# A Mamba-2 mixer and two layers of local attention on one core: preparation and norm dealt over tiles, roots spread by transposes, C with B in quarters

## The chip, the cores and the metric

One NeuronCore of one Trainium2 chip runs the whole program as one launch. The metric is device time in microseconds; the numbers are medians over runs. The engines are PE (TensorE, matrix products and transposes), DVE (VectorE), ACT (ScalarE), POOL (GpSimd) and SP (SyncE, which issues the DMAs).

## The reference

The input is x of 8 sequences of 512 tokens with 128 channels. Two blocks follow each other, each on a layer norm, each added to x. The first is a Mamba-2 mixer with 16 heads:

```python
G = jnp.einsum('bihn,bjhn->bhij', Cm, Bm)
Y = jnp.einsum('bhij,bjhc->bihc', A_ss * G, X)
gate = jnp.einsum('hoc,bthc->btho', W_gate, x) + b_gate
Yg = (gate * Y).reshape(B, T, D)
return Yg @ W_out.T + b_out
```

The second is two layers of local attention (8 heads of 64, windows of 64 tokens) and a gated feed-forward:

```python
qkv = h @ wqkv
q = l2norm(q) * qs
k = l2norm(k) * ksc
q, k = rotary_xpos(q, k)
o = local_attention(q, k, v)
x = x + o @ wo
h = shift_token(x)
h = (h - mu) / jnp.sqrt(var + 1e-05) * lg + lb
h = h @ w1 + b1
a, g = jnp.split(h, 2, axis=-1)
x = x + (a * jax.nn.gelu(g, approximate=False)) @ w2 + b2
```

## The kernel before

The program has two phases, and each engine's list of instructions is written out by Python loops. Every engine runs its list in order; semaphores (`has`, `wait_ge`, `then_inc`) tie the lists together. Nothing is reordered by a scheduler.

**The mixer** (`mixer_phase`) runs one body for each sequence s. After the projections of B and C, 8 pairs of heads follow (k = 0 to 7). For each pair PE forms the differences of the decays (`differences`, L475) and the products of C with B (`products`, L458), ACT takes the exponential (L570), DVE multiplies both (L792, `m_AG`), POOL masks (L624), and PE multiplies with X (`intra`, L344). Before the change `products` lays two products side by side in the array: the even head on rows 0 to 63 and the odd one on rows 64 to 127, each with 128 columns of weights and 128 moving ones, four chunks of tokens each. The next pair's products wait until DVE has taken the last pair's (`ag_done`). The norm of a sequence is split into steps (`norm`: sums, centring, squares, variance, and xn after POOL's `inverse_root`) that stand among the heads of another sequence. For the last sequence there are no further heads, so its steps are put between tiles of the layers: `mixer_end` calls them by a table `ends_of` with keys (layer, sequence, tile, place). A last step is `turn_second` (L306), PE's four transposes of xn (`m_xn`) into `m_I`.

**The layers** (`layers_phase`) run 2 layers x 8 sequences x 4 tiles of 128 tokens, and I name a tile (l, s, t). The loop is `over_layers`. A tile is pipelined over four steps of the loop: `now` is projected to v, k, q (L1117, each as three products of parts in fp32r), squared on ACT (L1445), multiplied by tables of cosine and sine on DVE (L1729 to L1732) and summed (L1739); POOL adds (L1544), takes the root (L1553) and multiplies (L1557), all on `f_rot`. One step later (`b1`) PE turns q and k (L1280), ACT copies them, PE forms the scores (masks L1318, L1326), DVE takes the maximum and subtracts (L1783, L1785). Then (`b2`) ACT takes the exponential (L1452), PE turns the probabilities (L1288), ACT copies them (L1475), PE multiplies with V (L1303), DVE divides (L1766, L1770); last (`b3`) PE turns the output (L1187). DVE's order in a step is: tables for k, place B, tables for q, in tile 2 the remainder of the next sequence's tokens (`rest_of_hT`, L1598, L1599), sums of squares, place A, place C, the division, and the scores.

The feed-forward of the sequence before is cut into parts (`half`) that stand at places A, B and C of tiles by the table `slots`: wo at (2, C), centre at (3, A), var at (3, B), rstd at (3, C), and so on. For var POOL takes the root of the variance over partitions (L1530). For rstd PE spreads it: four ordinary products of the broadcast column with the identity (L1146), which DVE then multiplies (L1661).

fp32r products need each weight in two parts. ACT makes the first part (`first_part_wqkv` L1356, `first_part_w1` L1362 and L1364), DVE the remainder (`rest_of_wqkv` L1575, `rest_of_w1` L1580). `first_bias` (L1609, L1610; PE's part L1096) and `tables` (L1587, L1589) belong to a layer too. Layer 0's are made within the mixer's last body, but for w1, which stands in `after(0, 0)`; all of layer 1's stand in `after(0, 1)`, ahead of tile (0, 2, 0). PE's product g0 of the first sequence (tile (0,2,0), place B) waits for both biases (`b1_done`).

## Time and profile before

| what | value |
|---|---|
| median of 3 runs | 1018.58 us (1018.29 to 1019.85) |
| the profiled execution | 1020.33 us, its span 1018.3 us |
| PE busy | 954.1 us, 94% of the span |
| DVE, ACT, POOL busy | 828.2, 702.0, 648.2 us |
| granted clock of PE, mean | 0.98 |

The span is the time between the first and the last instruction of the profile. Its rows are read so: start in us from the span's start, duration, engine, line, output<-inputs, shapes, how many are merged, and in brackets how long the engine was idle before and what ended that. An fp32 product shows as two passes in the rows (16 rows for 8 products), an fp32 transpose as one. The mixer takes the first 305 us, the layers the rest.

### The profile page before, as it was taken

The numbers are of one execution on the slowest core, as the hardware profiler recorded it, in microseconds if no ns is written. First come the engines' busy times: TensorE is split into PE (matmuls) and PEld (weight loads), VectorE is DVE, ScalarE is ACT, GpSimd is POOL, SyncE is SP. The second block draws the span as 40 slices with busy tenths as digits, with TensorE's granted clock in tenths as the row PEclk, the third lists the DMA queues.
The fourth block names the chain that finished last, engine by engine and source line by source line (L and its number), as shares of the span: only waits on it lengthen the run. The fifth ranks groups of instructions, "written<-read, shape, count | busy, mean of one in ns | idle before, by whom it ended". The sixth has DMA issues, their size and how long they took to land.

```text
span 1018.3 us, 28762 instructions
## 1 busy us (share of the span) xinstructions
PE 954.1 (94%) x11010; PEld 706.5 (69%) x11010; DVE 828.2 (81%) x1621; ACT 702.0 (69%) x1238; POOL 648.2 (64%) x509
## 2 busy tenths in 40 slices
PE   5999999999987699999999999999999999999987
PEld 2766666766666477777777776877877777777765
DVE  3578878877788778888888889888888888888863
ACT  4687688678764458676686776867767678676663
POOL 1434643553457776787787787877878778787730
PEclk9799999999997899999999999999999999999999
DMA  3400000000003011010010101001101111011000
GB/s 112 133 5 6 2 6 5 5 4 6 9 20 96 17 23 27 18 32 18 23 28 17 33 18 28 23 22 28 28 16 42 30 24 38 18 43 28 23 17 21
DMA packets 21026, 27.82 MB, mean 27 GB/s; under 512 B 3292, under 2 KB 13084, under 8 KB 20508
## 3 DMA queue, kind: packets, MB, share of 16 engines
q1 hardware_dynamic: 20892, 25.98, 10.0%
q8 instruction: 90, 1.47, 0.6%
q14 instruction: 44, 0.36, 0.1%
HBM read 8.18 MB, written 2.10 MB: 10 GB/s over the span
## 4 chain that ended last, share of the span: by engine, by line
PE 56%; POOL 14%; DVE 11%; issue 10%; ACT 7%; DMA 1%; SPq 0%; POOLq 0%; DVEq 0%; ACTq 0%
PE f_bank L1117 13%; PE m_G L458 6%; POOL f_ssq L1553 5%; PE f_bank L1303 5%; PE f_bank L1160 4%; PE f_bank L1326 4%; POOL f_rot L1557 4%; PE m_Y L344 3%; POOL f_rot L1544 3%; DVE f_hT_rest L1599 3%; PE f_bank L1288 2%; DVE f_ssq L1739 2%; ACT m_CT L556 2%; PE f_bank L1280 2%; PE m_diff L475 2%
## 5 line engine op out<-in xcount | busy, mean ns | idle before, releaser
L1544 POOL TENSOR_TENSOR f_rot<-f_rot,f_by_sin 128x512 f32<-128x512 f32 x128 | 169.6, 1329 | 115.5 <-DVE f_by_sin L1732 115.5
L624 POOL TENSOR_SCALAR_AFFINE_SELECT m_AG<-m_AG 128x512 f32<-128x512 f32 x128 | 97.4, 785 | 147.2 <-DVE m_AG L792 146.4
L1553 POOL TENSOR_TENSOR f_ssq<-f_ssq,half_neg 128x16 f32<-128x16 f32 x64 | 187.6, 2931 | 5.3
L1557 POOL TENSOR_TENSOR f_rot<-f_rot,f_ssq 128x1024 f32<-128x1024 f32 x64 | 121.9, 1905 | 10.0 <-POOL f_ssq L1553 1.3
L792 DVE TENSOR_TENSOR m_AG<-m_G,m_decay 128x512 f32<-128x512 f32 x128 | 82.5, 686 | 39.0 <-PE m_G L458 36.8
L1783 DVE TENSOR_REDUCE f_top<-f_bank 128x4 f32<-128x512 f32 x128 | 87.8, 686 | 24.8 <-PE f_bank L1326 24.8
L1729 DVE TENSOR_TENSOR f_rot<-f_bank,f_cos 128x512 f32<-128x512 f32 x128 | 87.6, 684 | 18.7 <-ACT f_sq L1445 18.7
L1445 ACT ACTIVATE f_sq<-f_bank 128x512 f32<-128x512 f32 x128 | 76.1, 594 | 36.0 <-PE f_bank L1117 29.1
L1458 ACT ACTIVATE f_V_here<-f_bank 128x512 f32<-128x512 f32 x64 | 38.4, 600 | 87.9 <-PE f_bank L1117 87.9
L1117 PE MATMUL f_bank<-f_wqkv_first,f_hT_first 128*128 128x512 f32 x192 | 94.9, 494 | 0.0
L1785 DVE TENSOR_TENSOR f_less<-f_bank,f_top 128x512 f32<-128x512 f32 x128 | 88.5, 692 | 4.4
L570 ACT ACTIVATE m_decay<-m_diff 128x512 f32<-128x512 f32 x128 | 69.3, 594 | 28.9 <-PE m_diff L475 28.8
L1117 PE MATMUL f_bank<-f_h2n_part,f_w1s_part 128*128 128x512 f32 (+3 forms) x306 | 84.3, 404 | 3.8 <-DVE f_b1s L1610 1.9
L1303 PEld LDWEIGHTS f_bank<-f_V_prev,f_PT 128*64 128x64 f32 x1024 | 65.9, 140 | 29.4 <-issue 27.2
L1452 ACT ACTIVATE f_probs<-f_less 128x512 f32<-128x512 f32 x128 | 80.4, 628 | 7.0 <-DVE f_less L1785 6.1
L458 PE MATMUL m_G<-m_CT,m_BT 64*128 64x128 f32 x1024 | 76.2, 289 | 7.5 <-DVE m_AG L792 5.5
L1739 DVE TENSOR_REDUCE f_ssq<-f_sq 128x8 f32<-128x512 f32 x128 | 81.5, 680 | 0.5
L458 PEld LDWEIGHTS m_G<-m_CT,m_BT 64*128 64x128 f32 x1024 | 64.5, 191 | 24.7 <-issue 23.9
L1475 ACT ACTIVATE f_PT<-f_bank 128x512 f32<-128x512 f32 x128 | 78.1, 611 | 3.1 <-PE f_bank L1288 1.9
L1280 PE MATMUL f_bank<-const,f_rot 128*128 128x128 f32 x512 | 69.6, 280 | 9.5 <-POOL f_rot L1557 9.4
L1303 PE MATMUL f_bank<-f_V_prev,f_PT 128*64 128x65 f32 x1024 | 75.1, 227 | 2.3 <-ACT f_PT L1475 1.9
L1117 PE MATMUL f_bank<-f_wqkv_first,f_hT_rest 128*128 128x512 f32 x192 | 76.3, 397 | 0.0
(171 smaller groups left out, 2440.1 us busy)
## 6 DMA issues: line engine op xcount, KB each, us to landing
f_V_prev<-f_V_here SPq DMA_DIRECT2D x112, 130.0 KB, 2.3
f_w<-wf SPq DMA_DIRECT2D x2, 1557.0 KB, 7.3
X<-x SPq DMA_DIRECT2D x8, 256.0 KB, 2.9
out<-X SPq DMA_DIRECT2D x7, 256.0 KB, 2.6
m_w_whole<-wm SPq DMA_DIRECT2D x1, 1096.0 KB, 6.8
m_of_i<-m_cum_parts SPq DMA_DIRECT2D x48, 8.0 KB
m_of_j<-m_cum_parts SPq DMA_DIRECT2D x48, 8.0 KB
const<-consts SPq DMA_DIRECT2D x1, 720.0 KB, 4.3
```

The source lines that it names most:

```text
L458: mm = pe.matmul(psG[e][:, cols], BT[r, p, cols], CT[r, p, cols], start=True, stop=True)
L624: pool.affine_select(ag, ag, pattern=[[0, NT], [1, P]], compare_op=ALU.is_ge, fill=0.0, base=0, channel_multiplier=-1).then_inc(causal_don ...
L1117: mm = pe.matmul(out, stationary(a), moving(b), start=(i == 0), stop=(i == 2))
L1280: mm = pe.transpose(bank[:, p * P:(p + 1) * P], rot[:, u % 2, at:at + P], ident)
L1303: mm = pe.matmul(psV[e][r, p * (DH + 1):(p + 1) * (DH + 1)], PT[:, e * 4 + p, r], V[:, u, 2 * p + e, :], start=True, stop=True)
L1544: pool.tensor_tensor(rot[:, u % 2, part], rot[:, u % 2, part], by_sin[:, part], ALU.add).then_inc(rot_done[0], 1)
L1553: pool.tensor_tensor(rnorm[:, :], ssq_c[:, :], half_neg[:, :], ALU.pow).then_inc(rnorm_done[0], 1)
L1557: pool.tensor_tensor(heads, heads, rnorm[:, :].unsqueeze(2).broadcast_to([P, 2 * HEADS, DH]), ALU.mult).then_inc(unit_done[0], 1)
L1729: dve.tensor_tensor(c, x, cos_t[G[0]][:, u, i, :].unsqueeze(1).broadcast_to([P, HEADS, DH]), ALU.mult)
L1739: dve.tensor_reduce(ssq[:, i * HEADS:(i + 1) * HEADS], sq[:, i, :].rearrange("p (h d) -> p h d", d=DH), AX.X, ALU.add).then_inc(ssq_done[0 ...
L1783: dve.tensor_reduce(top[:, h], scores, AX.X, ALU.max).then_inc(top_done[0], 1)
L1785: dve.tensor_tensor(less[:, h, :], scores, top[:, h].unsqueeze(2).broadcast_to([P, 4, P]), ALU.subtract).then_inc(less_done[0], 1)
```

## The change

- `mixer_phase`, `products`: the weights (B) of each product are split in two halves of 64 columns, h = 0 and 1, whose outputs go to partitions 0 to 63 and 64 to 127 of the bank. A pair has 16 products of 64 x 64 instead of 8 of 64 x 128, in the order h outside, e inside; the last four of a pair count up `g_full` instead of the last two.
- `rstd`: the four products become transposes of the broadcast column.
- ACT and DVE get `prepare(l, s)`, called in tile 2 of each sequence. On ACT it stands between places B and C, on DVE between A and C. Layer 1's preparation is dealt over sequences 2 to 7 (ACT from 1), one piece each. What stays in `after(0, 1)` is `first_bias`. The remainder of w1 of layer 0 goes from the end of (0, 0, 3) to the end of (0, 1, 2).
- The norm's last steps move: on DVE sums, squares, variance and xn go behind the scores of tiles (0,0,1), (0,0,2), (0,0,3), (0,1,0) (a new place, "end"); on POOL the root goes from (0,0,3) to (0,1,0); on PE the transposes go from (0,1,0) to (0,1,1).

```diff
--- before.py
+++ after.py
@@ -167,7 +167,7 @@
     bc_done, gate_full, gate_done = counted("bc_done", 2 * PAIRS), counted("gate_full", 1), counted("gate_done", 1)
     start_done, fade_done = counted("start_done", 1), counted("fade_done", 1)
     diff_full, decay_done = counted("diff_full", MH), counted("decay_done", MH)
-    g_full, ag_done, y_full = counted("g_full", MH), counted("ag_done", MH), counted("y_full", MH)
+    g_full, ag_done, y_full = counted("g_full", 2 * MH), counted("ag_done", MH), counted("y_full", MH)
     causal_done = counted("causal_done", MH)
     bt_done, xf_done, delta_done = counted("bt_done", 6), counted("xf_done", 1), counted("delta_done", 3)
     state_done, i_full, mix_done = counted("state_done", 3), counted("i_full", 1), counted("mix_done", 3)
@@ -453,11 +453,14 @@
                     has(pe, ag_done, s, 2 * k)
                 for c in range(NT):
                     cols = slice(c * P, (c + 1) * P)
-                    for e in range(2):
-                        r, p = slice(NS * e, NS * e + NS), ORDER[2 * k + e] // 2
-                        mm = pe.matmul(psG[e][:, cols], BT[r, p, cols], CT[r, p, cols], start=True, stop=True)
-                        if c == NT - 1:
-                            mm.then_inc(g_full[1], 1)
+                    for h in range(2):
+                        of = slice(c * P + 64 * h, c * P + 64 * h + 64)
+                        for e in range(2):
+                            r, p = slice(NS * e, NS * e + NS), ORDER[2 * k + e] // 2
+                            mm = pe.matmul(psG[e][64 * h:64 * h + 64, cols], BT[r, p, of], CT[r, p, cols], start=True,
+                                           stop=True)
+                            if c == NT - 1:
+                                mm.then_inc(g_full[1], 1)
 
             def differences(k):
 
@@ -786,7 +789,7 @@
                 norm(1, s - 1, 0)
             for k in range(MH // 2):
                 for h in (2 * k, 2 * k + 1):
-                    has(dve, g_full, s, 2 * k + 2)
+                    has(dve, g_full, s, 4 * k + 4)
                     has(dve, decay_done, s, h + 1)
                     has(dve, y_full, s, HQ * (h // HQ - 1))
                     dve.tensor_tensor(AG[:, h % (2 * HQ), :], psG[h % 2][:, :], decay[:, h % 4, :],
@@ -1143,8 +1146,7 @@
 
                 has(pe, rstd_done, G)
                 for t in range(first, end):
-                    mm = pe.matmul(bank[:, t * P:(t + 1) * P], rstd[:, t:t + 1].broadcast_to([P, P]), ident,
-                                   start=True, stop=True)
+                    mm = pe.transpose(bank[:, t * P:(t + 1) * P], rstd[:, t:t + 1].broadcast_to([P, P]), ident)
             elif name == "out":
 
                 if G[0] < DEPTH - 1:
@@ -1360,6 +1362,8 @@
                 act.wait_ge(w1s_done, 3 * l)
 
             act.activation(w1s[:, :], w[l][:, F_1:F_1 + 2 * HID], ACT.Copy, scale=vec[:, l, 6:7]).then_inc(w1s_done, 1)
+
+        def split_w1(l):
             act.wait_ge(w1s_done, l * 3 + 1)
             act.activation(w1s_parts[0][:, l, :], w1s[:, :], ACT.Copy).then_inc(w1s_done, 1)
 
@@ -1380,14 +1384,20 @@
 
         early = {2: early_tokens, 3: lambda: early_weights(0), 4: lambda: early_weights(1), 5: early_masks}
 
-        def after(l, s):
-            if (l, s) == (0, 0):
-                first_part_w1(0)
-            elif s == 1 and l + 1 < DEPTH:
-                act.wait_ge(w_loaded, 16 * (DEPTH - 1))
-                for n in range(3):
-                    first_part_wqkv(l + 1, n)
-                first_part_w1(l + 1)
+        def prepare(l, s):
+
+            if l == 0:
+                if s == 0:
+                    first_part_w1(0)
+                elif s == 1:
+                    split_w1(0)
+                elif s < 5:
+                    act.wait_ge(w_loaded, 16 * (DEPTH - 1))
+                    first_part_wqkv(1, s - 2)
+                elif s == 5:
+                    first_part_w1(1)
+                elif s == 6:
+                    split_w1(1)
 
         def half(name, G):
             cols = tokens_in(G)
@@ -1431,7 +1441,7 @@
                 half(name, B)
 
         def main():
-            over_layers(act, tile, after)
+            over_layers(act, tile)
             finish()
 
         def tile(l, s, t):
@@ -1497,6 +1507,8 @@
                     has(act, q_full, seq_back(l, s, 1), NT)
                 tokens_of(seq_back(l, s, -1), 1 - odd)
             f_slot(l, s, t, "B", half)
+            if t == 2:
+                prepare(l, s)
             f_slot(l, s, t, "C", half)
             mixer_end(act_end, l, s, t, "C")
 
@@ -1580,9 +1592,9 @@
             dve.tensor_tensor(w1s_parts[1][:, l, :], w1s[:, :], w1s_parts[0][:, l, :].bitcast(F32),
                               ALU.subtract).then_inc(w1s_done, 1)
 
-        def tables(l):
-
-            for i in range(2):
+        def tables(l, of=(0, 1)):
+
+            for i in of:
                 scale = scales[:, l, i:i + 1, :].broadcast_to([P, NT, DH])
                 dve.tensor_tensor(cos_t[l][:, :, i, :], tab[:, 2 * i, :, :], scale, ALU.mult).then_inc(tab_done, 1)
                 for a, b in ((0, 32), (32, 0)):
@@ -1632,14 +1644,18 @@
                 dve.memset(part, 0.0).then_inc(cleared, 1)
 
         def after(l, s):
-            if (l, s) == (0, 0):
-                rest_of_w1(0)
-            elif s == 1 and l + 1 < DEPTH:
-                for n in range(3):
-                    rest_of_wqkv(l + 1, n)
-                rest_of_w1(l + 1)
+            if s == 1 and l + 1 < DEPTH:
                 first_bias(l + 1)
-                tables(l + 1)
+
+        def prepare(l, s):
+
+            if l == 0:
+                if s in (2, 6):
+                    tables(1, (0 if s == 2 else 1,))
+                elif 2 < s < 6:
+                    rest_of_wqkv(1, s - 3)
+                elif s == 7:
+                    rest_of_w1(1)
 
         def x_of(G):
             s, a, b = taken(G)
@@ -1755,6 +1771,8 @@
                 sums_of_squares(1, 1)
                 sums_of_squares(0, 2)
             f_slot(l, s, t, "A", half)
+            if t == 2:
+                prepare(l, s)
             f_slot(l, s, t, "C", half)
             mixer_end(dve_end, l, s, t, "C")
             if b2:
@@ -1784,6 +1802,9 @@
                     has(dve, top_done, G, 2 * u + e + 1)
                     dve.tensor_tensor(less[:, h, :], scores, top[:, h].unsqueeze(2).broadcast_to([P, 4, P]),
                                       ALU.subtract).then_inc(less_done[0], 1)
+            mixer_end(dve_end, l, s, t, "end")
+            if (l, s, t) == (0, 1, 2):
+                rest_of_w1(0)
 
         return early, main, dve_end
 
@@ -1825,7 +1846,7 @@
         def _(pe):
             early, main, ends_of = layers["tensor"](pe)
             ends = mixer["tensor"](pe, early)
-            ends_of |= {(0, 0, 0, "C"): ends["quarter"], (0, 0, 1, "B"): ends["out"], (0, 1, 0, "C"): ends["turn"]}
+            ends_of |= {(0, 0, 0, "C"): ends["quarter"], (0, 0, 1, "B"): ends["out"], (0, 1, 1, "C"): ends["turn"]}
             main()
 
         @block.scalar
@@ -1839,15 +1860,15 @@
         def _(pool):
             early, main, ends_of = layers["gpsimd"](pool)
             ends = mixer["gpsimd"](pool, early)
-            ends_of |= {(0, 0, 3, "B"): ends["norm"]}
+            ends_of |= {(0, 1, 0, "B"): ends["norm"]}
             main()
 
         @block.vector
         def _(dve):
             early, main, ends_of = layers["vector"](dve)
             ends = mixer["vector"](dve, early)
-            ends_of |= {(0, 0, 0, "C"): ends["combine"], (0, 0, 1, "B"): ends["out"], (0, 0, 1, "C"): ends["sums"],
-                        (0, 0, 2, "B"): ends["squares"], (0, 0, 3, "B"): ends["variance"], (0, 1, 0, "C"): ends["norm"]}
+            ends_of |= {(0, 0, 0, "C"): ends["combine"], (0, 0, 1, "B"): ends["out"], (0, 0, 1, "end"): ends["sums"],
+                        (0, 0, 2, "end"): ends["squares"], (0, 0, 3, "end"): ends["variance"], (0, 1, 0, "end"): ends["norm"]}
             main()
```

DVE, from the end of tile (0,0,1) to the sums of squares of (0,0,2), before. L656 and L658 are the norm's sums, L663 and L706 its centring and squares, L1783 and L1785 the scores of the tile.

```order
L656 TENSOR_REDUCE norm_ends<-X 128x4
L658 TENSOR_SCALAR norm_ends<-norm_ends 128x4
L1783 TENSOR_REDUCE f_top<-f_bank 128x4
L1785 TENSOR_TENSOR f_less<-f_bank,f_top 128x512
L1783 TENSOR_REDUCE f_top<-f_bank 128x4
L1785 TENSOR_TENSOR f_less<-f_bank,f_top 128x512
L1729 TENSOR_TENSOR f_rot<-f_bank,f_cos 128x512
L1731 TENSOR_TENSOR f_by_sin<-f_bank,f_sin 128x8x32
L1732 TENSOR_TENSOR f_by_sin<-f_bank,f_sin 128x8x32
L663 TENSOR_TENSOR m_centred<-X,norm_ends 128x512
L706 TENSOR_TENSOR m_csq<-m_centred 128x512
L1729 TENSOR_TENSOR f_rot<-f_bank,f_cos 128x512
```

The same stretch now, to tile (0,0,2)'s scores and the norm behind them:

```order
L1801 TENSOR_REDUCE f_top<-f_bank 128x4
L1803 TENSOR_TENSOR f_less<-f_bank,f_top 128x512
L659 TENSOR_REDUCE norm_ends<-X 128x4
L661 TENSOR_SCALAR norm_ends<-norm_ends 128x4
...
L1610 TENSOR_TENSOR f_hT_rest<-XT,f_hT_first 64x512
L1611 TENSOR_TENSOR f_hT_rest<-XT,f_hT_first 64x511
L1755 TENSOR_REDUCE f_ssq<-f_sq 128x8 x2
...
L1801 TENSOR_REDUCE f_top<-f_bank 128x4
L1803 TENSOR_TENSOR f_less<-f_bank,f_top 128x512
L666 TENSOR_TENSOR m_centred<-X,norm_ends 128x512
L709 TENSOR_TENSOR m_csq<-m_centred 128x512
```

The sums went behind the scores of (0,0,1); centring and squares went from between the tables of k and q of (0,0,2) behind its scores.

POOL in tile (0,0,3) and the tile after it, before (L1544 adds, L1550 to L1557 are bound, root and product; L607 is the norm's inverse root):

```order
L1544 TENSOR_TENSOR f_rot<-f_rot,f_by_sin 128x512 x2
L607 TENSOR_TENSOR norm_ends<-norm_ends,half_neg 128x4
L1550 TENSOR_SCALAR f_ssq<-f_ssq 128x16
L1553 TENSOR_TENSOR f_ssq<-f_ssq,half_neg 128x16
L1557 TENSOR_TENSOR f_rot<-f_rot,f_ssq 128x1024
L1544 TENSOR_TENSOR f_rot<-f_rot,f_by_sin 128x512 x2
```

and now (L1556, L1562 to L1569, L610):

```order
L1556 TENSOR_TENSOR f_rot<-f_rot,f_by_sin 128x512 x2
L1562 TENSOR_SCALAR f_ssq<-f_ssq 128x16
L1565 TENSOR_TENSOR f_ssq<-f_ssq,half_neg 128x16
L1569 TENSOR_TENSOR f_rot<-f_rot,f_ssq 128x1024
L1556 TENSOR_TENSOR f_rot<-f_rot,f_by_sin 128x512 x2
L610 TENSOR_TENSOR norm_ends<-norm_ends,half_neg 128x4
L1562 TENSOR_SCALAR f_ssq<-f_ssq 128x16
L1565 TENSOR_TENSOR f_ssq<-f_ssq,half_neg 128x16
L1569 TENSOR_TENSOR f_rot<-f_rot,f_ssq 128x1024
```

The inverse root went from ahead of the bound, root and product of (0,0,3) to ahead of those of (0,1,0).

DVE in tile 2 of sequence 2, now (L1610, L1611 are the remainder of the tokens, L1755 the sums of squares, L1688 adds y, L1670 adds wo, L1784 and L1788 divide):

```order
L1610 TENSOR_TENSOR f_hT_rest<-XT,f_hT_first 64x512
L1611 TENSOR_TENSOR f_hT_rest<-XT,f_hT_first 64x511
L1755 TENSOR_REDUCE f_ssq<-f_sq 128x8 x2
L1688 SCALAR_TENSOR_TENSOR XT<-f_bank,f_vec,XT 128x512
L1599 TENSOR_TENSOR f_cos<-f_tab,f_scales 128x4x64
L1601 TENSOR_TENSOR f_sin<-f_tab,f_scales 128x4x32 x2
L1670 TENSOR_TENSOR XT<-f_bank,XT 128x512
L1784 RECIPROCAL f_rden<-f_bank 128x4 x2
L1788 TENSOR_TENSOR f_o_tok<-f_bank,f_rden 128x4x64 x2
```

A set of tables (L1599, L1601) stands between the two additions; before, the addition of wo followed that of y at once. In sequences 3 to 5 a remainder of wqkv stands there, in 6 the other tables, in 7 the remainder of w1.

## Rows read from the trace of the kernel before

**Rows 1.** The page, part 1: busy us of each engine (share of the span) xinstructions.
```profile
PE 954.1 (94%) x11010; PEld 706.5 (69%) x11010; DVE 828.2 (81%) x1621; ACT 702.0 (69%) x1238; POOL 648.2 (64%) x509
```

**Rows 2.** Busy time by stretches: us, each engine's busy (xcount), PEclk, DMA share, GB/s.
```profile
331.50:374.70 43.20, 30.85 (x329) 25.64 (x326) 33.90 (x71) 23.55 (x43) 32.23 (x22) 0.84 0.10 23
374.70:420.50 45.80, 43.03 (x452) 32.24 (x451) 40.13 (x87) 33.02 (x59) 31.90 (x22) 1.00 0.09 22
503.30:544.60 41.30, 40.69 (x439) 30.83 (x438) 36.33 (x74) 29.69 (x53) 31.81 (x22) 1.00 0.11 25
793.10:834.90 41.80, 41.19 (x443) 31.29 (x443) 36.90 (x76) 29.78 (x53) 31.89 (x22) 1.00 0.13 31
```

**Rows 3.** Timeline of PE, layer 0: start, us, line, shapes, xcount [idle before <-releaser].
```profile
340.07 1.97 PE L1280 MATMUL f_bank<-const,f_rot 128*128 128x128 f32 x8 [3.96 <-POOL f_rot L1557]
...
355.09 1.09 PE L306 MATMUL m_I<-const,m_xn 128*128 128x128 f32 x4 [3.83 <-DVE m_xn L675]
...
360.32 0.54 PE L1117 MATMUL f_bank<-f_wqkv_first,f_hT_first 128*128 128x512 f32 x1
...
363.00 1.04 PE L1280 MATMUL f_bank<-const,f_rot 128*128 128x128 f32 x8
```

**Rows 4.** Timeline of DVE, tile (0,0,2).
```profile
327.29 0.68 DVE L663 TENSOR_TENSOR m_centred<-X,norm_ends 128x512 f32<-128x512 f32 x1
328.01 1.64 DVE L706 TENSOR_TENSOR m_csq<-m_centred 128x512 f32<-128x512 f32 x1
```

**Rows 5.** Timeline of POOL, tiles (0,0,3) and (0,1,0).
```profile
342.67 1.02 POOL L607 TENSOR_TENSOR norm_ends<-norm_ends,half_neg 128x4 f32<-128x4 f32 x1
...
358.22 1.90 POOL L1557 TENSOR_TENSOR f_rot<-f_rot,f_ssq 128x1024 f32<-128x1024 f32 x1
```

**Rows 6.** Timeline of ACT, tile (0,1,0).
```profile
352.35 0.64 ACT L1475 ACTIVATE f_PT<-f_bank 128x512 f32<-128x512 f32 x1
```

**Rows 7.** Timelines of PE (the first two) and DVE, end of sequence 1.
```profile
390.38 1.36 PE L1096 MATMUL f_bank<-f_vec,f_w 128*128 128x1 f32 x12
...
396.27 0.94 PE L1117 MATMUL f_bank<-f_h2n_part,f_w1s_part 128*128 128x512 f32 x3 [1.94 <-DVE f_b1s L1610]
...
393.33 1.89 DVE L1575 TENSOR_TENSOR f_wqkv_rest<-f_w,f_wqkv_first 128x512 fp32r<-128x512 f32 x3
...
395.13 0.86 DVE L1580 TENSOR_TENSOR f_w1s_part<-f_w1s,f_w1s_part 128x682 fp32r<-128x682 f32 x1
...
396.38 0.48 DVE L1589 TENSOR_TENSOR f_sin<-f_tab,f_scales 128x128 f32<-128x128 f32 x2
```

**Rows 8.** Who waited for whom, whole span: us, times, longest.
```profile
ACT f_h2T L1342 <- DVE XT L1654: 50.2, 16, 3.3
```

**Rows 9.** Groups of PE's instructions, shapes apart: xcount | busy us, mean ns.
```profile
L1187 PE MATMUL f_bank<-const,f_o_tok 128*128 128x128 f32 x256 | 38.5, 273 | 1.6 <-DVE f_o_tok L1770 1.6
...
L1146 PE MATMUL f_bank<-const,f_rstd 128*128 128x128 f32 x128 | 18.1, 283 | 3.4 <-POOL f_rstd L1530 3.4
```

**Rows 10.** Timelines of PE's weight loads and POOL, tile 0 of layers 0 and 1.
```profile
521.72 1.03 PEld L1280 LDWEIGHTS f_bank<-const,f_rot 128*128 128x128 f32 x8
...
519.74 1.91 POOL L1557 TENSOR_TENSOR f_rot<-f_rot,f_ssq 128x1024 f32<-128x1024 f32 x1
...
811.98 1.03 PEld L1280 LDWEIGHTS f_bank<-const,f_rot 128*128 128x128 f32 x8
...
809.56 1.91 POOL L1557 TENSOR_TENSOR f_rot<-f_rot,f_ssq 128x1024 f32<-128x1024 f32 x1
```

**Rows 11.** Timelines of PE and DVE: C with B, and the scores.
```profile
178.69 1.16 PE L458 MATMUL m_G<-m_CT,m_BT 64*128 64x128 f32 x16 [0.56 <-DVE m_AG L792]
...
179.89 1.29 DVE L792 TENSOR_TENSOR m_AG<-m_G,m_decay 128x512 f32<-128x512 f32 x2 [0.56 <-PE m_G L458]
...
507.51 1.04 PE L1326 MATMUL f_bank<-f_kT,f_qT 64*64 64x128 f32 x32
...
508.78 0.69 DVE L1783 TENSOR_REDUCE f_top<-f_bank 128x4 f32<-128x512 f32 x1 [0.40 <-PE f_bank L1326]
```

## The prediction

> **What bounds the kernel now.** I read the page first, then busy time by stretches, then the timelines of PE, DVE, ACT and POOL side by side at four places. PE is busy 94% of the span [rows 1]; what counts is where it isn't. In layer 0 a sequence (four tiles) takes 41.3 us and PE works 40.69 of them [rows 2]. Two stretches are worse. The one that spans the last tiles of sequence 0 and the first of sequence 1 takes 43.2 us with 30.85 us of PE work, at a clock of 0.84; the next takes 45.8 [rows 2]. So about 2 + 4.5 us over a full period stand there, and since the first of these sequences has no feed-forward yet, more could go.
>
> Why, in the first stretch: PE waits 3.96 us for POOL's rotated q and k of tile (0,0,2), and 3.83 us for the last sequence's second norm (m_xn), in tile (0,1,0) [rows 3]. Both times it comes back slow: eight transposes take 1.97 us at 340.07 and 1.04 us at 363.00. I name tiles (layer, sequence, tile) as the code does.
>
> **1. The norm dealt to other tiles.** On DVE the centring and the squares (0.68 + 1.64, start to start 2.3 us [rows 4]) stood ahead of tile (0,0,2)'s sums of squares; now they stand behind its scores. The sums of the norm (a reduction of the form of f_top's, 0.69 us [rows 11], and a short product) move ahead of that tile's tables, where DVE has to wait for ACT's squares anyway. I count 0.3 us of them. So POOL starts its root about 2.0 us earlier, and PE's 3.96 us wait shrinks by that. In tile (0,0,3) DVE is back where it was: the squares now run there. But POOL's inverse root (1.02 us [rows 5]) no longer stands ahead of that tile's rotation, and the variance is out of its way too, so q and k of (0,0,3) are ready some 1.4 us earlier. In tile (0,1,0) PE no longer waits for the norm. The next thing it needs there is ACT's second copy of the transposed probabilities, which ended at 352.35 + 0.64 = 353.0 [rows 6] and moves some 2 us forward with its inputs. After it PE has half of the products with V, the masks and the scores, some 1.8 us at full clock. Tile (0,1,1) then starts at about 353.0 - 2.0 + 1.8 = 352.8 instead of 360.32 [rows 3], 7.5 us earlier.
>
> That isn't kept. What is late next is POOL: its product for (0,1,0) ended at 358.22 + 1.90 = 360.1 [rows 5]. It gains 1.4 us from the tile before and 1.3 from the w1 remainder (0.86 us [rows 7]) that no longer precedes the tables and from the shorter DVE queue, and it loses the root's 1.02, which is now in this tile: about 358.5. PE reaches its transposes 2.7 us after the tile's start, at 355.5, and waits 3 us: 358.5 instead of 363.00, 4.5 us earlier. After such a wait the rows show half clock; the same eight transposes cost 0.9 us more, and the products behind them lose as well. I take **-4.0 us** for this part; the ends are -2.0 (all that follows until the next tile at half clock) and -5.5 (the clock stays up).
>
> **2. The preparation of layer 1.** Before, it stood in one lump after sequence 1. There, DVE's three remainders of wqkv (1.89 us) and one of w1 (0.86) stood ahead of first_bias, for whose result PE waited 1.94 us; the tables (0.48 and its likes) followed, and delayed the banks of the next products [rows 7]. Now only first_bias is left. Its own products on PE (1.36 us, some 1.2 to the next block [rows 7]) stay. The remainder of w1 of layer 0 (0.86) is added behind the scores of tile (0,1,2), where 0.5 us of DVE's waits take some of it in and the root of the feed-forward's norm passes the rest, some 0.4, to PE. So the period becomes 41.3 + 1.2 + 0.4 = 42.9 instead of 45.8: **-2.8 us** (ends -2.0 and -4.0).
>
> On ACT the dealt pieces cost nothing. They stand ahead of the copy into h2T, and ACT waits there for DVE's addition, 50.2 us in 16 times [rows 8], so over 3 us a time against pieces of under 0.9. If that cover went, h2T would be late by the piece.
>
> On DVE six pieces now stand in tile 2 of sequences 2 to 7, each between the addition of y and that of wo. A wqkv remainder is 1.89 / 3 = 0.63, w1's is 0.86, a set of tables 0.4 + 0.48 = 0.8 or so [rows 7]. Behind them DVE waits 0.40 us for the scores [rows 11], so 0.2 to 0.4 us of each goes on to the tables of tile 3, to POOL, and to the q and k that PE turns in the next tile 0. That is the narrow place of layer 0: POOL ends there at 519.74 + 1.91 = 521.65, and PE's load starts at 521.72 [rows 10]. Six pieces cost 3 x 0.2 + 3 x 0.35 = 1.7 us.
>
> **3. The roots spread by transposes.** The four products that spread rstd over partitions take 18.1 / 64 = 0.283 us each; a transpose of the same size takes 38.5 / 256 = 0.150 [rows 9]. Four of them give PE back 0.5 us a sequence. In layer 0 that ends at the narrow place just named: POOL's chain doesn't depend on it, and 0.2 us at most is kept (the load then is no longer hidden under the product before it). In layer 1 PE also turns the output (its period is 41.8 us [rows 2]), so it comes later than POOL: 811.98 against 809.56 + 1.91 = 811.47 [rows 10], and the 0.5 fits. So: ten periods of layer 0 at -0.2 = -2.0, six of layer 1 at -0.47 = -2.8, two halves at the end, -0.3. With the +1.7 above: **-3.4**, of which I take -3.0, since two of the ten overlap the stretches of parts 1 and 2. Ends: -1 (nothing in layer 0, pieces at full size) and -5.
>
> **4. C with B by quarters.** Before, two products of 64 rows by 128 columns share the array; now four of 64 by 64 with the same 128 moving columns. The scores are of just this form: their block takes 1.04 us against 1.16 [rows 11]. But their first weights load beneath the masks' products; here they don't, so I take 0.07 of the 0.12. And DVE starts 1.27 us after the scores' start, 1.20 after the start of C with B [rows 11]: the scores release by four increments, the old products by two, the new ones by four. The Trainium skill, TensorE: Matmul & The Clock Gate (section The cost: per-tile semaphore tail), has each increment add about 26 ns to the tail; by that the two more cost 0.05 us wherever DVE waits, and the sum of this part would be -8 x (5 x 0.07 - 2 x 0.05) = -2.0. The rows say 0.07, and that with the load not in it. In a sequence of the mixer, five of the eight blocks are followed by PE's own work (gain 0.07 each) and two, those of pairs 1 and 2, stand in a handshake: the next block waits until DVE has taken this one (loss about 0.06 each); one is off the path behind ACT. That is 0.35 - 0.12 = 0.2 for each of 8 sequences, less in the last: **-1.5 us**. Ends: 7 x 0.12 x 8 = -6.7, and +1 if only the tail is left.
>
> **Sum**: -4.0 - 2.8 - 3.0 - 1.5 = -11.3 us. The profiled execution took 1020.33 us (span 1018.3), so 1009.0; it stands 1.75 us over the median of 1018.58, and for the median I forecast **1007.3 us**.
>
> **The rivals.**
> A. The wait moves. PE, freed from the norm, waits for POOL in (0,1,1), at half clock through its products and into the next tile. For it: POOL is the next to end [rows 5], and both waits of over 3.8 us left PE slow [rows 3]. Against: DVE and POOL themselves run 2 us ahead. Part 1 gives 2 and part 3 gives 1.5: -7.8, 1010.8 us.
> B. The quarters give the whole 0.12 us in all 7 blocks that are followed. For it: the block of the scores [rows 11]. Against: DVE's later start. -6.5 instead of -1.5: 1002.3 us.
> C. Slower. The quarters of one half don't run side by side. Then 32 passes go in pairs, and a block takes 1.16 us more; with 7 of 8 blocks on the path that is 7 x 8 x 1.16 = 65 us on top of the other parts' -9.8, 1074 us; it decides from 0.2 us a block on. The scores' block speaks against it; but there one product's neighbours are two columns halves of one row half, here two row halves, in turn. The Trainium skill, TensorEngine Tiling (Array Packing), section Key Properties, lets different tiles run in parallel but has a change of tiling mode drain the array; C with B lies between blocks of other forms before as after, so I count no further drain.
> D. DVE's pieces hit harder than they give: each passes whole to PE (6 x 0.8 = 5 us), and transposes give nothing in layer 0. Then parts 2 and 3 give 2: about 1011.
>
> **How the numbers follow.** My forecast (1004.5 to 1010) gets 0.55, A 0.15, B 0.15, D 0.11, C 0.04. The time is that of the forecast. A range from **1002.5 to 1011.5** takes in A and D and half of B. A measurement tells 0.2% (2 us) from no change: faster 0.94, same 0.02, slower 0.04.
>
> **What would show it.** In the profile after: no wait for m_xn in (0,1,0); PE's longest wait early in layer 0 is for POOL's rotation in (0,1,1), 2 to 3.5 us. The stretch from one hT_rest to the next falls from 45.8 to about 43 at sequence 1 to 2. Full periods of layer 0 stay within 0.3 us of 41.4, those of layer 1 fall from 41.8 [rows 2] to 41.3. Spreading takes 0.6 us for four. C with B takes about 1.1 us a block, DVE starts 1.25 us after it, and each sequence of the mixer gets 0.2 us shorter. The forecast is wrong if the mixer gains over 0.5 us a sequence (B) or loses, if layer 1 doesn't fall (part 3), or if POOL's wait in (0,1,1) exceeds 4 us (A).

## The result and the profile after

| kernel | median us (range, runs) | ratio to the kernel before, 95% interval |
|---|---|---|
| before | 1019.22 (1018.29 to 1022.59, 4) | 1 |
| changed | 1010.13 (1009.22 to 1011.52, 4) | 0.9906 [0.988, 0.9932] |

The change is faster by 9.1 us; I forecast 11.3. The profiled execution took 1011.52 us with a span of 1009.5, so profile against profile it is 8.8 us. The page's first part:

```profile
PE 943.3 (93%) x11970; PEld 690.5 (68%) x11970; DVE 829.7 (82%) x1621; ACT 702.2 (70%) x1238; POOL 648.2 (64%) x509
```

PE works 10.8 us less than in [rows 1]. Busy time by stretches of the changed kernel (columns as in [rows 2], between the same landmarks, DVE's hT_rest):

```profile
329.20:371.30 42.10, 33.61 (x381) 27.32 (x382) 35.94 (x72) 24.43 (x46) 32.35 (x22) 0.92 0.10 24
371.30:414.20 42.90, 40.20 (x445) 31.11 (x444) 37.83 (x76) 29.31 (x52) 31.82 (x22) 1.00 0.10 24
...
497.00:538.40 41.40, 40.53 (x436) 30.38 (x435) 36.97 (x77) 30.42 (x55) 31.93 (x22) 1.00 0.10 24
786.40:827.80 41.40, 40.80 (x439) 30.81 (x439) 36.95 (x76) 29.79 (x53) 31.95 (x22) 1.00 0.13 31
```

The four stretches were 43.20, 45.80, 41.30 and 41.80 [rows 2]. Now the timeline of PE, the last product of the mixer (L324) and all waits for POOL of 0.8 us and more up to the first spreading of rstd (L1149):

```profile
313.64 1.16 PE L324 MATMUL m_I<-m_w_rest,m_y_gated 128*128 128x128 f32 x8 [1.30 <-DVE m_y_gated L699]
317.52 1.54 PE L1282 MATMUL f_bank<-const,f_rot 128*128 128x128 f32 x8 [2.72 <-POOL f_rot L1569]
...
338.13 1.67 PE L1282 MATMUL f_bank<-const,f_rot 128*128 128x128 f32 x8 [4.13 <-POOL f_rot L1569]
...
347.89 1.09 PE L1282 MATMUL f_bank<-const,f_rot 128*128 128x128 f32 x8 [0.89 <-POOL f_rot L1569]
...
358.42 1.49 PE L1282 MATMUL f_bank<-const,f_rot 128*128 128x128 f32 x8 [2.64 <-POOL f_rot L1569]
...
384.21 0.62 PE L1149 MATMUL f_bank<-const,f_rstd 128*128 128x128 f32 x4 [2.32 <-POOL f_rstd L1542]
```

The wait for m_xn [rows 3] is gone, and in its place stand a wait of 2.64 us for POOL, as forecast, and one of 2.32 us for the root of the feed-forward's norm, which I had not forecast. The kernel before had these ends:

```profile
313.42 0.82 PE L324 MATMUL m_I<-m_w_rest,m_y_gated 128*128 128x128 f32 x5 [1.22 <-DVE m_y_gated L696]
...
387.02 1.13 PE L1146 MATMUL f_bank<-const,f_rstd 128*128 128x128 f32 x8 [0.22 <-POOL f_rstd L1530]
```

From the one to the other I call **the first stretch**: 387.02 - 313.42 = 73.60 us before, 384.21 - 313.64 = 70.57 after. The 8.8 us are then 3.0 there, 6.0 behind it (1018.3 - 387.02 = 631.3 against 1009.5 - 384.21 = 625.3), and -0.2 ahead of it. The mixer is faster, but at the end of it this execution lost 0.66 us that the one before did not (292.28 to 313.64 us against 292.72 to 313.42, at a granted clock of 0.92 against 1.00). Such chance is large here: executions of one kernel lie 1 to 7 us apart, with a mean granted clock between 0.976 and 0.993. So a difference of less than some 3 us between two variants can't be told from their times alone, and each experiment is read by its times and by stretches of its trace.

Where the first stretch lost time: DVE and POOL in tile (0,0,2), and at the end of (0,1,2) (timelines of DVE, then POOL, twice):

```profile
335.63 0.68 DVE L666 TENSOR_TENSOR m_centred<-X,norm_ends 128x512 f32<-128x512 f32 x1
336.35 2.27 DVE L709 TENSOR_TENSOR m_csq<-m_centred 128x512 f32<-128x512 f32 x1
...
335.79 2.29 POOL L1569 TENSOR_TENSOR f_rot<-f_rot,f_ssq 128x1024 f32<-128x1024 f32 x1
...
378.29 2.19 DVE L1592 TENSOR_TENSOR f_w1s_part<-f_w1s,f_w1s_part 128x682 fp32r<-128x682 f32 x1
...
377.85 1.91 POOL L1569 TENSOR_TENSOR f_rot<-f_rot,f_ssq 128x1024 f32<-128x1024 f32 x1
...
383.05 1.02 POOL L1542 TENSOR_TENSOR f_rstd<-f_var_eps,half_neg 128x4 f32<-128x4 f32 x1
```

The remainder of w1 took 0.86 us before [rows 7]; it now takes 2.19. POOL's product, which began just ahead of it, ends at 377.85 + 1.91 = 379.76, and the remainder ends 0.72 us after that: of its 0.86 us of work it had done next to nothing until POOL was through. The squares took 1.64 us [rows 4] and now take 2.27: they begin while POOL is in its product and end 0.54 us after it (335.79 + 2.29 = 338.08, 336.35 + 2.27 = 338.62). The product itself takes 2.29 instead of 1.90 [rows 5], since it began while DVE was in the centring. The Trainium skill, SBUF — State Buffer, section Who interferes with whom, has a DVE instruction with two inputs in SBUF contend with a GpSimd instruction that reads SBUF, the later one blocked until the first is done; the trace agrees, with 0.86 us turned into 2.19.

### The profile page after: what moved, and what is told of

It is laid out like the page before. It is cut to its first block, busy times and chain, and to the rows that moved or that the text cites. A ratio compares the mean times of both kernels' runs of the same rounds, so it can differ in the third digit from the quotient of the medians.

```text
span 1009.5 us, 30682 instructions
## 1 busy us (share of the span) xinstructions
PE 943.3 (93%) x11970; PEld 690.5 (68%) x11970; DVE 829.7 (82%) x1621; ACT 702.2 (70%) x1238; POOL 648.2 (64%) x509
## 4 chain that ended last, share of the span: by engine, by line
PE 51%; POOL 19%; issue 10%; DVE 10%; ACT 8%; DMA 1%; SPq 0%; POOLq 0%; DVEq 0%; ACTq 0%
PE f_bank L1120 12%; POOL f_ssq L1565 8%; PE m_G L460 6%; POOL f_rot L1569 5%; PE f_bank L1162 4%; PE f_bank L1305 4%; POOL f_rot L1556 3%; PE f_bank L1328 3%; PE m_Y L344 3%; DVE f_hT_rest L1611 2%; PE f_bank L1290 2%; ACT m_CT L559 2%; DVE f_ssq L1755 2%; PE f_bank L1282 2%; PE m_diff L478 2%
## 5 line engine op out<-in xcount | busy, mean ns | idle before, releaser
L1556 POOL TENSOR_TENSOR f_rot<-f_rot,f_by_sin 128x512 f32<-128x512 f32 x128 | 169.3, 1327 | 106.8 <-DVE f_by_sin L1748 106.8
L1569 POOL TENSOR_TENSOR f_rot<-f_rot,f_ssq 128x1024 f32<-128x1024 f32 x64 | 122.5, 1914 | 10.0 <-POOL f_ssq L1565 1.3
L1755 DVE TENSOR_REDUCE f_ssq<-f_sq 128x8 f32<-128x512 f32 x128 | 81.4, 677 | 0.5
L460 PE MATMUL m_G<-m_CT,m_BT 64*64 64x128 f32 x2048 | 72.1, 279 | 8.9 <-DVE m_AG L795 8.2
L1290 PE MATMUL f_bank<-const,f_probs 128*128 128x128 f32 x512 | 72.4, 280 | 6.9 <-ACT f_probs L1462 6.9
L1120 PE MATMUL f_bank<-f_wqkv_rest,f_hT_first 128*128 128x512 f32 x192 | 76.0, 396 | 0.0
```

The costliest lines, as they stand in the source:

```text
L460: mm = pe.matmul(psG[e][64 * h:64 * h + 64, cols], BT[r, p, of], CT[r, p, cols], start=True, stop=True)
L1120: mm = pe.matmul(out, stationary(a), moving(b), start=(i == 0), stop=(i == 2))
L1290: mm = pe.transpose(psS[e][:, p * P:(p + 1) * P], probs[:, e * 4 + p, :], ident)
L1556: pool.tensor_tensor(rot[:, u % 2, part], rot[:, u % 2, part], by_sin[:, part], ALU.add).then_inc(rot_done[0], 1)
L1569: pool.tensor_tensor(heads, heads, rnorm[:, :].unsqueeze(2).broadcast_to([P, 2 * HEADS, DH]), ALU.mult).then_inc(unit_done[0], 1)
L1755: dve.tensor_reduce(ssq[:, i * HEADS:(i + 1) * HEADS], sq[:, i, :].rearrange("p (h d) -> p h d", d=DH), AX.X, ALU.add).then_inc(ssq_done[0 ...
```

## The experiments

**Each part undone alone** in the changed kernel, on one chip (kernel before: 1018.99 us).

Norm: the tables of places as before (the lines are PE's, POOL's and DVE's).

```diff
-(0, 1, 1, "C"): ends["turn"]
+(0, 1, 0, "C"): ends["turn"]
-(0, 1, 0, "B"): ends["norm"]
+(0, 0, 3, "B"): ends["norm"]
-(0, 0, 1, "end"): ends["sums"], (0, 0, 2, "end"): ends["squares"], (0, 0, 3, "end"): ends["variance"], (0, 1, 0, "end"): ends["norm"]
+(0, 0, 1, "C"): ends["sums"], (0, 0, 2, "B"): ends["squares"], (0, 0, 3, "B"): ends["variance"], (0, 1, 0, "C"): ends["norm"]
```

> The changed kernel with part 1 alone undone: the norm of the mixer's last sequence stands again in the tiles where it stood before (sums ahead of the score work in tile (0,0,1), squares in (0,0,2), variance and POOL's inverse root in (0,0,3), turn and norm in (0,1,0)). Everything else stays changed. My theory (part 1 gives 4.0 us of the 9.1 measured): about 1014.1 us, ratio to the kernel before 0.995; PE's wait of about 3.8 us for m_xn in tile (0,1,0) is back, and the wait of 2.64 us for POOL in (0,1,1) is gone. Rival A (the wait only moves, part 1 gives 2 us): 1012.1 us, ratio 0.993. If the gain came from the other parts alone: 1010.1 us, ratio 0.991.

Measured: 1009.82 us (1007.40 to 1014.82), ratio 0.990 [0.9875, 0.9926]: undoing part 1 costs nothing that can be measured. My theory expected 4 us, a ratio of 0.995, and falls. Timeline of PE in its profile:

```profile
315.91 1.16 PE L324 MATMUL m_I<-m_w_rest,m_y_gated 128*128 128x128 f32 x8 [1.28 <-DVE m_y_gated L699]
...
355.84 0.63 PE L306 MATMUL m_I<-const,m_xn 128*128 128x128 f32 x4 [3.02 <-DVE m_xn L678]
...
387.96 0.62 PE L1149 MATMUL f_bank<-const,f_rstd 128*128 128x128 f32 x4 [1.21 <-POOL f_rstd L1542]
```

The first stretch is 72.05 us, 1.5 longer, and the wait for m_xn is back. But the wait for rstd at its end is 1.21 us, not 2.32; the remainder of w1 falls beside less of POOL's product there and takes 1.06 us.

Preparation: `prepare` out, `after` in, as before (DVE's lines; ACT's pieces go back in the same way).

```diff
-            if t == 2:
-                prepare(l, s)
...
-            if (l, s, t) == (0, 1, 2):
-                rest_of_w1(0)
...
+            if (l, s) == (0, 0):
+                rest_of_w1(0)
+            elif s == 1 and l + 1 < DEPTH:
+                for n in range(3):
+                    rest_of_wqkv(l + 1, n)
+                rest_of_w1(l + 1)
+                first_bias(l + 1)
+                tables(l + 1)
```

> The changed kernel with part 2 alone undone: layer 1's preparation in one lump after sequence 1, w1 of layer 0 after sequence 0, no pieces in the tiles. My theory (the lump costs 2.8 us more, the six DVE pieces cost 1.7 us that are saved): 1010.1 + 1.1 = 1011.2 us, ratio 0.992; the stretch at sequence 1 to 2 is about 45.7 us again and the six periods with pieces fall from 41.35 to 41.49 us to about 41.15, the level of the two after them. Rival D (pieces pass whole to PE, 5 us): the undone kernel would be faster, 1008 us. Rival that pieces cost nothing and the transposes give nothing in layer 0: those periods stay at 41.4, 1013 us, ratio 0.994.

Measured: 1011.16 us, ratio 0.991 [0.9888, 0.9933]. That is the time I expected, but the interval takes in the changed kernel's 0.9906 and the 1008 us of rival D (0.989), and ends just short of the other's 0.994. So the trace has to decide. Busy time of this kernel by stretches, the first full one and the one of the lump:

```profile
326.40:368.80 42.40, 33.19 (x380) 27.37 (x381) 36.48 (x73) 24.84 (x46) 32.09 (x22) 0.92 0.10 24
368.80:414.10 45.30, 42.37 (x445) 32.71 (x444) 40.36 (x86) 32.12 (x57) 31.89 (x22) 0.96 0.10 22
```

The stretch of the lump is 45.3 us, where I expected 45.7. But the first stretch (from L324 to L1149) is only 68.90 us (310.92 to 379.82), with a wait for rstd of 0.22: with the remainder of w1 back at its old place it is 1.7 us shorter than in the changed kernel. One instruction of DVE that comes once a sequence, over seven sequences (the instructions of one line, x7; behind the durations in ns stand the first and the last start in us), in the changed kernel and then in this one:

```profile
L1611 DVE TENSOR_TENSOR f_hT_rest<-XT,f_hT_first x7: 1666/1668/1674, 414.2 to 662.7; 64x511 fp32r<-64x511 f32 x7
```

```profile
L1605 DVE TENSOR_TENSOR f_hT_rest<-XT,f_hT_first x7: 1665/1667/1668, 414.1 to 661.0; 64x511 fp32r<-64x511 f32 x7
```

Six periods take 248.5 us with the pieces and 246.9 without: the six pieces cost 1.6 us, as I had it (1.7), and neither rival's price (5 us, or nothing) fits.

Roots: `pe.transpose(...)` in L1149 back to `pe.matmul(..., start=True, stop=True)`.

> The changed kernel with part 3's spreading undone: rstd is spread over partitions by ordinary products again; the DVE pieces stay. My theory (0.2 us a period in layer 0, 0.47 in layer 1, 0.3 at the end): 1010.1 + 4.7 = 1014.8 us, ratio 0.9956; layer 0's periods with pieces 41.6 to 41.7, layer 1's 41.8. Rival D's half (transposes give nothing in layer 0): periods of layer 0 unchanged at 41.35 to 41.49, only layer 1 and the end grow: 1010.1 + 3.1 = 1013.2 us, ratio 0.994 or less.

Measured: 1014.34 us (9 runs), ratio 0.9951 [0.9933, 0.9968]: 4.2 us, against my 4.7 and the rival's 3.1. It is slower than the changed kernel clear of the noise, but the times don't part the two theories. The same line in layer 0:

```profile
L1612 DVE TENSOR_TENSOR f_hT_rest<-XT,f_hT_first x7: 1662/1668/1669, 414.0 to 663.5; 64x511 fp32r<-64x511 f32 x7
L1612 DVE TENSOR_TENSOR f_hT_rest<-XT,f_hT_first x4: 1661/1669/1670, 746.1 to 871.3; 64x511 fp32r<-64x511 f32 x4
```

In layer 0 six periods take 249.5 us instead of 248.5, 0.17 each, where the rival had none. In layer 1 (the second row) one takes 125.2 / 3 = 41.73 against (910.3 - 745.0) / 4 = 41.33 in the changed kernel, whose row is:

```profile
L1611 DVE TENSOR_TENSOR f_hT_rest<-XT,f_hT_first x5: 1667/1668/1670, 745.0 to 910.3; 64x511 fp32r<-64x511 f32 x5
```

Quarters: two products of 64 x 128 and two increments, as before.

```diff
-for h in range(2):
-    of = slice(c * P + 64 * h, c * P + 64 * h + 64)
...
+for e in range(2):
+    mm = pe.matmul(psG[e][:, cols], BT[r, p, cols], CT[r, p, cols], start=True, stop=True)
```

> The changed kernel with part 4 alone undone: C with B by two products of 64 rows by 128 columns a tile, releases by two increments. My theory after the trace (0.27 us a sequence of the mixer, where I forecast 0.2): 1010.1 + 2.2 = 1012.3 us, ratio 0.993; the mixer's plain sequences take 35.62 us again instead of 35.35. Rival (the profiled runs only differ in how they started, and the mixer gives nothing over a whole run): 1010.1 us, ratio 0.991. Rival B (the full 0.12 us in every block): 1016 us and more.

Measured: 1012.52 us, ratio 0.9922 [0.9899, 0.9945]. By the medians that is 2.4 us, by the ratios 1.6; the interval takes in the rival's 0.991 (the mixer gives nothing), which the traces decide. Timelines of PE and DVE in one sequence of the mixer, the changed kernel and then this one:

```profile
176.37 1.10 PE L460 MATMUL m_G<-m_CT,m_BT 64*64 64x128 f32 x32 [0.21 <-DVE m_AG L795]
179.03 1.10 PE L460 MATMUL m_G<-m_CT,m_BT 64*64 64x128 f32 x32 [0.64 <-DVE m_AG L795]
181.68 1.10 PE L460 MATMUL m_G<-m_CT,m_BT 64*64 64x128 f32 x32 [0.20 <-DVE m_AG L795]
185.08 1.10 PE L460 MATMUL m_G<-m_CT,m_BT 64*64 64x128 f32 x32
187.87 1.10 PE L460 MATMUL m_G<-m_CT,m_BT 64*64 64x128 f32 x32
...
177.59 1.29 DVE L795 TENSOR_TENSOR m_AG<-m_G,m_decay 128x512 f32<-128x512 f32 x2 [0.65 <-PE m_G L460]
```

```profile
176.57 1.16 PE L458 MATMUL m_G<-m_CT,m_BT 64*128 64x128 f32 x16
179.21 1.16 PE L458 MATMUL m_G<-m_CT,m_BT 64*128 64x128 f32 x16 [0.57 <-DVE m_AG L792]
181.86 1.16 PE L458 MATMUL m_G<-m_CT,m_BT 64*128 64x128 f32 x16
185.31 1.16 PE L458 MATMUL m_G<-m_CT,m_BT 64*128 64x128 f32 x16
188.16 1.16 PE L458 MATMUL m_G<-m_CT,m_BT 64*128 64x128 f32 x16
...
177.78 1.29 DVE L792 TENSOR_TENSOR m_AG<-m_G,m_decay 128x512 f32<-128x512 f32 x2 [0.64 <-PE m_G L458]
```

A block that PE's own work follows is 0.06 us nearer to the next with quarters (2.79 against 2.85). In the handshake (the first three starts) the distances are 2.66 and 2.65 against 2.64 and 2.65: no gain, and no loss to speak of. A quiet sequence of the mixer takes 35.35 us in the profiles with quarters and 35.61 here, as in the kernel before.

**The same kernel again, and part 1 from the other side** (kernel before: 1019.65 us).

> The changed kernel once more, as it is, beside the three others on one chip: how far its median and its profile repeat. Both theories on part 1: 1010.1 us again, ratio 0.991, within 1.5 us. In its profile, if stretches of the layers' first tiles repeat: last mixer exponential to the third hT_rest 133.6 us; if the windows of half clock fall by chance: up to 1.5 us away from that.

Measured: 1009.05 us, ratio 0.9894 [0.9873, 0.9914]. The first stretch is 70.52 us (309.20 to 379.72), so it repeats to 0.05 (and in the four other profiles with the norm and the remainder at the same places it is 70.36 to 70.68). What follows doesn't: busy time of this kernel in the 20 us around the wait for rstd, the first execution and then this one:

```profile
372.00:392.00 20.00, 17.64 (x215) 14.01 (x213) 18.59 (x38) 10.95 (x21) 14.03 (x10) 1.00 0.08 19
```

```profile
372.00:392.00 20.00, 17.62 (x161) 14.35 (x160) 16.61 (x33) 12.33 (x24) 14.46 (x11) 0.91 0.09 21
```

In the second the granted clock fell from 2.4 to 1.2 GHz for a part of the window (0.91 on average), and the stretch that was 42.90 us took 44.50. In the six profiles with a wait of 2.31 to 2.33 us there (these two, quarters undone, roots undone, and two below) the clock of these 20 us was 0.91 five times. In the five profiles with the dealt preparation and 1.21 us or less there (norm undone and four below) it was 1.00 each time. With the preparation undone PE waits 0.22 us for rstd and soon after, at 389.01, 2.33 us for the biases; in the 8 us from 387.82 on its clock is 0.83 and then 0.74. The stretch of 42.90 us is 44.5 in four of the five executions whose clock fell at rstd, and 45.1 in the fifth, which had the roots undone.

Part 1 alone in the kernel before (the tables of places of the first diff, the other way round, with DVE's call at the new place "end"):

> The kernel before with part 1 alone: the norm's steps stand in the tiles of the changed kernel, all else is as before. My forecast gave part 1 4.0 us: 1015 us, ratio 0.996. The theory since part 1 was undone alone (the wait moves to POOL in tile (0,1,1) and to the root of the feed-forward's norm, so it gives 0 to 1.5 us): 1017.5 to 1019 us, ratio 0.9985 to 1.000.

Measured: 1015.86 us (9 runs), ratio 0.9961 [0.9946, 0.9976], 3.8 us faster. Here my forecast of part 1 is right, and the theory that it gives nothing is wrong. Timeline of PE:

```profile
312.55 1.16 PE L324 MATMUL m_I<-m_w_rest,m_y_gated 128*128 128x128 f32 x8 [1.22 <-DVE m_y_gated L696]
...
382.74 1.13 PE L1146 MATMUL f_bank<-const,f_rstd 128*128 128x128 f32 x8 [0.22 <-POOL f_rstd L1530]
```

The first stretch is 70.19 us, 3.4 less than before, and PE waits 0.22 us for rstd, for no remainder of w1 stands there. So part 1 and the remainder's new place act on each other.

The remainder of w1 moved ahead of the addition of wo in the same tile:

```diff
-            if (l, s, t) == (0, 1, 2):
-                rest_of_w1(0)
...
+                if s == 1:
+                    rest_of_w1(0)
```

> The changed kernel with one step moved: DVE's remainder of w1 of layer 0 stands in tile (0,1,2) ahead of the addition of wo, not behind the scores. In the changed kernel it takes 2.19 us beside POOL's product of 1024 columns, and 1.06 us with that product nearly over (part 1 undone). Theory (both engines work from SBUF at once and DVE is held up): 0.9 us or less beside POOL's power, PE's wait for rstd falls from 2.32 to about 1.1, 1.2 us faster than the changed kernel, about 1009 us, ratio 0.990. Rival (the wait for rstd comes from POOL's own queue): the wait stays at 2.3 us and the time at 1010.1 us.

Measured: 1007.72 us, ratio 0.9877 [0.9856, 0.9899], 1.3 us under the changed kernel beside it, which is within the noise. Timeline of DVE, and busy time by stretches:

```profile
370.15 0.86 DVE L1592 TENSOR_TENSOR f_w1s_part<-f_w1s,f_w1s_part 128x682 fp32r<-128x682 f32 x1
```

```profile
367.30:408.90 41.60, 40.54 (x445) 31.12 (x444) 36.57 (x77) 29.28 (x52) 32.31 (x22) 1.00 0.10 24
```

The remainder takes 0.86 us, the wait for rstd is 0.68 instead of 2.33, the first stretch is 69.15 (309.73 to 378.88), and the clock behind it is 1.00. The trace bears the theory out. The stretch that was 42.90 us, or 44.50 where the clock fell, is 41.60 now, hardly more than a plain period of 41.4.

The rest of the norm one tile later (lines of PE and ACT, of POOL, of DVE), with a place "A" at the start of POOL's tile and "B" on ACT:

```diff
-(0, 1, 1, "C"): ends["turn"]
+(0, 1, 2, "B"): ends["turn"]
-(0, 1, 0, "B"): ends["norm"]
+(0, 1, 1, "A"): ends["norm"]
-(0, 0, 3, "end"): ends["variance"], (0, 1, 0, "end"): ends["norm"]
+(0, 1, 0, "end"): ends["variance"], (0, 1, 1, "C"): ends["norm"]
```

> The changed kernel with the rest of the norm one tile later: DVE's variance behind the scores of tile (0,1,0), POOL's root at the start of (0,1,1), DVE's norm in (0,1,1) where DVE waits 2.88 us for the products with V, its turn on PE and ACT's copy in (0,1,2). Theory (POOL's root, 1.02 us, and DVE's variance, 0.84 us, stand in the chain whose end PE waits 2.64 us for in (0,1,1)): the wait falls to about 0.8 us, the stretch from PE's transposes at 338.1 to the next wait is 1.9 us shorter, about 1008.2 us, ratio 0.989. Rival (what is gained there is waited for again at rstd in (0,1,2), as when part 1 was undone): 1010 us, with a wait for rstd of over 3 us.

Measured: 1005.73 us (1003.42 to 1010.47), ratio 0.9857 [0.9833, 0.9881], 3.3 us under the changed kernel beside it, more than the 1.9 expected; the profiled execution is the slowest of the five. Timeline of PE:

```profile
338.42 1.97 PE L1282 MATMUL f_bank<-const,f_rot 128*128 128x128 f32 x8 [4.30 <-POOL f_rot L1571]
...
357.08 1.09 PE L1282 MATMUL f_bank<-const,f_rot 128*128 128x128 f32 x8 [1.03 <-POOL f_rot L1571]
...
381.93 0.62 PE L1149 MATMUL f_bank<-const,f_rstd 128*128 128x128 f32 x4 [1.00 <-POOL f_rstd L1543]
```

From the transposes of (0,0,2) to those of (0,1,0) it takes 357.08 - 338.42 = 18.66 us against 358.42 - 338.13 = 20.29 in the changed kernel, and PE waits 1.03 us, not 2.64. So POOL's root and DVE's variance did stand in the chain. The first stretch is 68.16 us, and the remainder of w1, whose place is the same, takes 0.86: the earlier chain brought it out of POOL's product.

**Three more on one chip** (kernel before: 1018.37 us). Half the increments in the quarters: `if c == NT - 1 and h:`, and DVE waits for two.

> The changed kernel with half the increments: only the quarters of the lower row half (the last two of a block) increment the semaphore that DVE waits for, so DVE is released by two increments again. In the changed kernel DVE starts 1.22 us after the block's start (176.37 to 177.59, pair 1), with part 4 undone 1.21 (176.57 to 177.78), though the block itself is 1.10 instead of 1.16 us long. Theory (each increment more delays the release, 0.03 us a piece from these rows): DVE starts about 1.15 us after, the pairs in the handshake (176.37 to 179.03 to 181.68, 2.66 and 2.65 us apart) get 0.06 us shorter each, and a plain sequence of the mixer falls from 35.35 to 35.2 us: about 1008.5 us, ratio 0.989. Rival (the start is set by the array's own drain, not by the increments): 1.22 us and 35.35 us stay, 1009 to 1010 us.

```profile
175.15 1.10 PE L460 MATMUL m_G<-m_CT,m_BT 64*64 64x128 f32 x32 [0.16 <-DVE m_AG L795]
177.77 1.10 PE L460 MATMUL m_G<-m_CT,m_BT 64*64 64x128 f32 x32 [0.60 <-DVE m_AG L795]
...
176.33 1.29 DVE L795 TENSOR_TENSOR m_AG<-m_G,m_decay 128x512 f32<-128x512 f32 x2 [0.62 <-PE m_G L460]
```

Measured: 1010.28 us, ratio 0.9913 [0.9888, 0.9938]: no difference that can be told from the time. In the timelines of PE and DVE above, DVE starts 1.18 us after the block instead of 1.22, and the handshake takes 2.62 us instead of 2.66. Two increments cost 0.04 us, somewhat over half of what I expected of them, and a quiet sequence of the mixer takes 35.28 us instead of 35.35, half of the gain that I expected. The Trainium skill, TensorE: Matmul & The Clock Gate, section The cost: per-tile semaphore tail, has some 26 ns for each, by which an estimate for two is 0.05 us; the trace, with 0.04, nearly agrees.

The centring and the squares in tile (0,0,2) at "C", ahead of the score work, instead of "end":

> The changed kernel with the norm's centring and squares moved within tile (0,0,2) from behind the scores to ahead of the score work. There POOL is in its power of 16 columns; behind the scores it is in its product of 1024. Theory (two-operand work from SBUF on both engines at once costs both): squares 1.64 us instead of 2.27, POOL's product 1.91 instead of 2.29, PE's transposes at the wait of 4.1 us start 0.4 us earlier; the score work is 2.3 us later, which delays ACT's exponentials but ends no later than before; together 0.5 us faster than the changed kernel, 1009 us, ratio 0.990. Rival (the later probabilities come to the front): PE waits for f_probs or f_PT by 1 us or more more than before after its transposes, 1010.5 us or slower.

Measured: 1009.09 us, ratio 0.9902 [0.988, 0.9923], the time of the changed kernel. Timelines of DVE and POOL:

```profile
329.71 0.69 DVE L709 TENSOR_TENSOR m_csq<-m_centred 128x512 f32<-128x512 f32 x1
...
329.26 0.52 POOL L1562 TENSOR_SCALAR f_ssq<-f_ssq 128x16 f32<-128x16 f32 x1 [2.05 <-DVE f_ssq L1755]
329.87 3.32 POOL L1565 TENSOR_TENSOR f_ssq<-f_ssq,half_neg 128x16 f32<-128x16 f32 x1
```

The squares take 0.69 us where nothing holds them. But now POOL's clamp takes 0.52 us and its power 3.32, against 0.25 and 2.93 elsewhere, and this power stands in the chain for which PE waits. The first stretch is 70.68 us (310.11 to 380.79), no better. POOL's product takes 1.90 us again instead of 2.29, but clamp and power give back 0.27 + 0.39 = 0.66. Neither theory named this; the gain of 0.5 us isn't there.

All three moves at once:

> The changed kernel with three steps moved at once: the rest of the norm one tile later, the remainder of w1 ahead of the addition of wo, the squares ahead of the score work of tile (0,0,2). The late norm alone was 1005.73 us (3.3 us under the changed kernel on the same chip), and in it the remainder took 0.86 us already where it stands, so the second step has little left to give. Theory: 1005 us, ratio 0.985; PE's waits of 4.3, 0.6, 1.0, 1.3 and 1.0 us in these tiles fall to 4.0, 0, 1.0, 1.3 and 0.7 or so. Rival (the remainder's step adds its full 1.3 us again): 1003.5 us, ratio 0.984. Rival (the squares ahead of the score work cost what they save): 1006 to 1007 us.

Measured: 1005.29 us (1004.88 to 1007.19), ratio 0.9868 [0.9844, 0.9891], as the first theory said. The first stretch is 68.02 us (310.24 to 378.26). It can't be told from the late norm alone. All five of its executions lie under all eight of the changed kernel (1008.36 to 1011.52, on other chips), and four of the late norm's five do; the fifth is 1010.47.

**Norm undone and the remainder moved, both** (kernel before: 1018.76 us).

> The changed kernel with part 1 undone and the remainder of w1 ahead of the addition of wo, both at once. It asks why part 1 gave 3.8 us alone in the kernel before (ratio 0.9961) and nothing when it was undone in the changed kernel (0.990 against 0.989 to 0.991). Theory (the two steps interact: where the norm is dealt, the remainder lies beside POOL's product and takes 2.19 us, with PE waiting 2.32 us for rstd; where it is not, 1.06 and 1.21): moving the remainder gives 0.2 to 0.5 us here against 1.3 us in the changed kernel, so about 1009.3 us, ratio 0.990, and part 1 is worth about 2 us once the remainder is out of its way (0.9877 with the norm dealt). Rival (no interaction; part 1's 3.8 us is lost elsewhere): the remainder's move gives 1.3 us here too, ratio 0.988, level with the kernel that has the norm dealt.

Measured: 1009.89 us (1006.75 to 1013.51), ratio 0.9902 [0.9872, 0.9932]. The remainder takes 0.86 us and the wait for rstd 0.23, yet the time is that of the norm undone alone. With the norm dealt the same move gave 1.3 us; the interval is too wide to shut out the rival's 0.988. The first stretch is 71.03 here (311.95 to 382.98), 1.0 us shorter than with the norm undone alone, against 1.4 with the norm dealt. The stretch behind it is 1.0 us shorter too (42.0 against 43.0), against 1.3, or 2.9 where the clock had fallen. So the traces speak for an interaction, mostly by way of the clock; the times alone don't show it.

| kernel | first stretch, us | wait for rstd | clock, 372 to 392 us |
|---|---|---|---|
| before | 73.60 | 0.22 | 1.00 |
| before with part 1 | 70.19 | 0.22 | 1.00 |
| changed, norm undone | 72.05 | 1.21 | 1.00 |
| the same, remainder moved | 71.03 | 0.23 | 1.00 |
| changed, two profiles | 70.57, 70.52 | 2.32, 2.33 | 1.00, 0.91 |
| changed with quarters, roots, increments or squares altered | 70.36 to 70.68 | 2.31 to 2.33 | 0.91 |
| changed, preparation undone | 68.90 | 0.22 | 0.96 |
| changed, remainder moved | 69.15 | 0.68 | 1.00 |
| changed, late norm | 68.16 | 1.00 | 1.00 |
| changed, all three moves | 68.02 | 0.22 | 1.00 |

## Why the prediction was right, and where it was not

The measured 1010.13 lies inside my range, but just outside the 1004.5 to 1010 of my own account, and nearer to the times of A (1010.8) and D (about 1011). The undone parts are worth 0 (norm), 1.0 (preparation with its pieces), 4.2 (roots) and 2.4 us (quarters) by their medians, 7.6 in sum. By the ratios, each to the kernel before on its own chip, they are -0.6, 0.4, 4.6 and 1.6. Each is uncertain by some 3.5, which leaves room for the 9.1 measured; only that of the roots is clear of the noise, and the others rest on the traces. For the same four my sum had 4.0, 1.1, 4.7 and 1.5.

**Part 1 is the term that was mis-sized.** The path at its end is as I put it: the wait for m_xn went, POOL's took its place, and PE's transposes stood at 358.42 where I had written 358.5. The wait of 3.96 us for POOL in tile (0,0,2) did not shrink by 2.0, as I had it; it is 4.13. PE's transposes start 1.9 us earlier there (338.13 against 340.07) because an earlier wait went, of 1.58 us for DVE's division at 335.45 in the kernel before, which stood in the same queue of DVE. Alone the part gives 3.8 us. Inside the change it gives 1.5 us of the first stretch (72.05 to 70.57), and in the times nothing. Two more steps failed. I had the squares at no cost in (0,0,3); they took 2.27 us, held up by POOL, and the centring ahead of them held POOL's product up by 0.4. And the remainder of w1, for which "some 0.4" was to pass to PE, was held until POOL's product was over, took 2.19 us, and made PE wait 2.32 us for rstd. That wait stands just where the clock can fall: where it did, in five profiles of six, the next stretch grew by 1.6 us (44.50 against 42.90). 1.5 gained and 1.6 lost would be the 0 of the experiment; that the loss comes this way in unprofiled runs too is inferred from the profiles, not seen. With the remainder moved, dealing the norm gives 71.03 - 69.15 = 1.9 us. That this is less than the 3.4 in the kernel before is partly the remainder too: there it stood in tile (0,1,0), in the chain that the norm was in. How the rest divides stays open.

**Part 2.** The stretch fell from 45.80 to 42.90, to the tenth as forecast, but that is luck, twice. It was so only in the execution shown; in the next one it was 44.50. And the terms were others: I had added 1.2 us for the products of first_bias and 0.4 for the remainder of w1 to a plain period. With the remainder moved, and first_bias where it was, the stretch is 41.60, so the remainder cost 1.3 us in it without a fall of the clock, and first_bias no more than some 0.3. The pieces on DVE cost 1.6 us against 1.7. ACT's show no cost: its waits for the addition still come to 51.6 us.

**Part 3.** Layer 0 gives 0.17 us a period where I took 0.2, layer 1 0.4 where I took 0.47. Spreading takes 0.62 us for four, against 1.13.

**Part 4** has its size, by other terms. The followed blocks give 0.06 where I had 0.07. The loss of 0.06 in the handshake isn't there: I took DVE's start behind the scores, 1.27 us, for the new one, and it is 1.22, since the shorter block pays for the added increments. So a quiet sequence is 0.26 us shorter, not 0.2. But in eight of ten profiles with quarters one sequence of the five takes 0.2 to 0.5 us more, for a reason that stays open. Five sequences take 177.3 us in the changed kernel, 176.9 in the one with the remainder moved, 176.8 to 177.3 in all ten with quarters and four increments, and 178.0 with quarters undone: 0.15 to 0.24 a sequence, some 1.2 to 1.9 us over eight, against my 1.5 (starts of the turned norm's copy on ACT, the first and the last of six, in these three kernels):

```profile
L538 ACT ACTIVATE XT<-m_I x6: 579/580/580, 90.5 to 267.8; 128x512 f32<-128x512 f32 x6
```

```profile
L538 ACT ACTIVATE XT<-m_I x6: 579/580/580, 87.7 to 264.6; 128x512 f32<-128x512 f32 x6
```

```profile
L535 ACT ACTIVATE XT<-m_I x6: 577/578/579, 90.7 to 268.7; 128x512 f32<-128x512 f32 x6
```

**The rivals.** A (the wait moves) was the nearest to what happened, but its price was off: its time was 1010.8, and the wait that mattered was the one for rstd, two tiles later than it said. B, C and D are out: a block gains 0.06 and not 0.12, quarters run side by side at 1.10 us a block, and the pieces cost 1.6 us.

## What to carry to other kernels

Before moving an instruction of DVE with two inputs in SBUF, look at what POOL does at its new place, and price it by that: 0.86 us became 2.19 here, and the same squares cost 0.69, 1.64 or 2.27. A step that is dealt off one chain stands in another one: write down which engine's chain ends there, and give the step to the tile where that engine idles, as the late norm does. And undo each part alone as well as do it alone: the norm gave 3.8 us alone and nothing that could be measured when it was undone in the whole. A stretch that comes out to the tenth is no proof of its terms either; move one term, as the remainder was moved here, and see what is left.

## What was not expected of the hardware

DVE's instructions with two inputs in SBUF and POOL's block each other over whole instructions, in both directions: the later one does its work when the earlier is done. DVE held POOL's clamp and power of 16 columns too (0.25 and 2.93 became 0.52 and 3.32). The price can be worked out: in five such pairs of these traces the later one ended after the earlier by its own free duration less 0.14 or 0.15 us (the remainder 0.72 of 0.86, the squares 0.54 of 0.69, POOL's product 1.77 of 1.91, its clamp 0.11 of 0.25, its power 2.79 of 2.93). DVE's subtraction of the scores, with one input in a bank, took its usual 0.69 us beside the same product (377.68 in the changed kernel). The regular tiles show the pattern: of the two halves of hT_rest, of like size, the first takes 0.72 us and the second 1.67, beside POOL's addition. Moving that one wasn't tried. The granted clock fell to half after five waits for rstd of 2.31 to 2.33 us and not after a sixth, in the same kernel as one of the five; nor did it fall after one of 3.13 us for POOL in tile (0,1,1), in the kernel with the remainder moved. So one profile of a stretch with such a wait isn't enough to price it.
